# Graph network kernel: adjacency scatters dealt anew over the stages, with one completion count per virtual tile

**Profile.** The page is one execution under the profiler, slowest core; times in us unless marked ns, Lnnn a source line. Parts: engine busy times, 40 slices in busy tenths (PEclk is TensorE's granted clock), DMA queues, the critical chain, the costliest instruction groups (busy, mean ns, idle before and its releaser), DMA issues. The chain is left out here.

```text
span 8982.4 us, 152361 instructions
## 1 busy us (share of the span) xinstructions
PE 6684.9 (74%) x40123; PEld 5145.7 (57%) x40123; DVE 5006.0 (56%) x17909; ACT 3105.0 (35%) x8333; POOL 4321.3 (48%) x4382
## 2 busy tenths in 40 slices
PE   6347777599552999999999957766367776677775
PEld 4247777577441666666666646555255554277775
DVE  3557777566645444444444456666655555644444
ACT  1035544488321000000000046666266664133332
POOL 0367777477765000000000147777177775077775
PEclk9556656799775999999999955555555555866555
DMA  3679888433100555555555522222322223222223
GB/s 105 91 190 282 279 279 278 107 87 86 39 1 28 187 188 191 187 187 186 191 188 188 179 50 55 54 53 54 37 54 54 54 54 46 118 52 52 52 52 51
DMA packets 611629, 1048.13 MB, mean 117 GB/s; under 512 B 197092, under 2 KB 440404, under 8 KB 575954
## 3 DMA queue, kind: packets, MB, share of 16 engines
q1 hardware_dynamic: 412834, 743.13, 26.0%
q0 software_dynamic: 151584, 282.98, 13.9%
q10 hardware_dynamic: 46480, 13.69, 1.0%
HBM read 851.64 MB, written 187.79 MB: 116 GB/s over the span
## 5 line engine op out<-in xcount | busy, mean ns | idle before, releaser
L1877 PE MATMUL ps_o<-hop_parts,hop_adj 128*128 128x384 bf16 x12985 | 2153.9, 326 | 159.4 <-ACT hop_parts L1903 159.4
L1877 PEld LDWEIGHTS ps_o<-hop_parts,hop_adj 128*128 128x128 bf16 x12985 | 1271.0, 98 | 1002.1 <-issue 157.1
L1910 POOL TENSOR_TENSOR a_d<-hop_norm,minus_half 128x1 f32<-128x1 f32 x49 | 44.4, 907 | 2264.6 <-DVE hop_norm L1959 2264.6
L2134 POOL DMA_INDIRECT g2p_got<-table_g,src_idx x832 | 820.0, 986 | 428.4 <-issue 221.5
L1521 POOL DMA_INDIRECT r_got<-table_r,rel_idx x832 | 809.2, 973 | 431.4 <-issue 213.3
L2134 POOL DMA_INDIRECT g1p_got<-table_g,src_idx x832 | 817.1, 982 | 320.6 <-issue 234.9
L797 POOL DMA_INDIRECT adj_dram<-t_val,t_idx x782 | 827.7, 1058 | 295.8 <-issue 252.7
L1125 POOL DMA_INDIRECT a_got<-table_vq,src_idx x832 | 804.0, 966 | 338.7 <-issue 237.4
L1009 ACT COPY g1w_t<-ps_t 128x512 f32<-128x512 f32 x5 | 2.9, 585 | 2280.5 <-PE ps_t L993 2280.5
L2285 DVE TENSOR_TENSOR gat_sums<-gat_sums,ps_o 128x132 f32 (+1 forms) x1560 | 454.2, 291 | 381.3 <-issue 374.7
L2177 PE MATMUL ps_o<-g2p_weighted,g2p_hot 128*128 128x129 f32 x1664 | 497.9, 454 | 150.4 <-DVEq L2313 130.1
(11 more groups left out here) (520 smaller groups left out, 14007.9 us busy)
## 6 DMA issues: line engine op xcount, KB each, us to landing
hop_adj<-adj_dram SPq DMA_DIRECT2D x265, 1568.0 KB, 6.8
adj_dram<-zeros SPq DMA_DIRECT2D x53, 1568.0 KB
acc<-key_dram SPq DMA_DIRECT2D x208, 256.0 KB, 4.4
rows_dram<-a_got SPq DMA_DIRECT2D x208, 256.0 KB, 4.4
v_rows<-rows_dram SPq DMA_DIRECT2D x208, 256.0 KB
table_r<-rel_o SPq DMA_DIRECT2D x50, 512.0 KB, 2.6
a_got<-table_vq,src_idx POOLq DMA_INDIRECT x832
g1p_got<-table_g,src_idx POOLq DMA_INDIRECT x832
```

Of the source, the lines that this page charges most:

```text
L1877: last = pe.matmul(bank(at), adj[slot][:, s * P:(s + 1) * P], rows(hop, s), start=(s == 0), stop=(s == TILES - 1 and extra))
L2134: pool.indirect_dma_start(got[:, j % STEPS, u, :], None, table, bass.IndirectOffsetOnAxis(ap=m.src_idx[:, c:c + 1], axis=0)).then_inc(s_ga ...
```

**Starting point.**

| | before |
|---|---|
| time, median of 3 | 8971.96 us |
| profiled execution, own time | 8983.9 us |
| its span | 8982.4 us |
| PE / PEld busy | 6684.9 / 5145.7 us |
| DVE / ACT / POOL busy | 5006.0 / 3105.0 / 4321.3 us |
| scatters (line 797), 782 of them | 827.7 us busy, mean 1058 ns |
| first and last scatter start | 1693.1, 2867.3 us |
| first work of the hops' block | 2887.31 us |

**Computes.**

```python
# layer 0: attention over edges, then
out = segment_sum(v[src] * attn, dst).reshape(N, HID) @ oW + ob
x = layer_norm(x + out, ln1_g, ln1_b)
h = gelu(layer_norm(x @ f1W + f1b, lnf_g, lnf_b)) @ f2W + f2b
x = layer_norm(x + h, ln2_g, ln2_b)
# then x = layernorm(x_in + x)
# layer 1: APPNP, K = 5 hops over the normalised adjacency
for _ in range(K):
    agg = segment_sum(norm * h[row], col)
    h = (1.0 - ALPHA) * agg + ALPHA * x
```

**Change tried.** One semaphore counts the scatters of each group of 256 columns (768 to 781 in the last), and Sync waits for group k just before it loads virtual tile k in the first hop. Pool's program in the hops' block begins with a call for all scatters that are left. The numbers asked for in front are: value pass 484, projection 34, ln1 and ln2 5 + 3 + 21 each, feed forward 13 ahead of the first power and 17 behind each, ln_l0 8 + 5 + 12. In the layer norms the scatters now stand ahead of each of the two powers and behind the second.

```diff
-                                m.t_val[:, c:c + 1], None).then_inc(m.s_scatter, 16)
+                                m.t_val[:, c:c + 1], None).then_inc(m.s_scatter[c // (2 * P)], 16)
...
-    m.s_scatter = ctx.enter_context(nc.semaphore("edges_scattered"))
+    m.s_scatter = [ctx.enter_context(nc.semaphore(f"edges_scattered{k}")) for k in range(XT)]
...
             @block.gpsimd
             def _(pool):
-                scatter_edges(m, pool, scatter[0])
                 for k, at in enumerate(halves):
+                    scatter_edges(m, pool, scatter[k])
                     pool.wait_ge(s_var, k + 1)
                     pool.tensor_tensor(rstd[:, at], var[:, at], m.minus_half[:, at], ALU.pow).then_inc(s_rstd, 1)
-                scatter_edges(m, pool, scatter[1])
+                scatter_edges(m, pool, scatter[2])
...
             @block.gpsimd
             def _(pool):
+                scatter_edges(m, pool, 13)
                 for i in range(NT // B):
...
-    value_pass(nc, sem, m, "v0", H0, 494)
+    value_pass(nc, sem, m, "v0", H0, 484)
...
-    project_rows(nc, sem, m, "oproj", normalised, m.w_o[:, :], residual, scatter=24)
-    layer_norm(nc, sem, m, "ln1", m.own[:, :, :], m.g_ln1[:, :], m.b_ln1[:, :], scatter=(16, 14))
+    project_rows(nc, sem, m, "oproj", normalised, m.w_o[:, :], residual, scatter=34)
+    layer_norm(nc, sem, m, "ln1", m.own[:, :, :], m.g_ln1[:, :], m.b_ln1[:, :], scatter=(5, 3, 21))
     feed_forward(nc, sem, m, m.own, m.own)
-    layer_norm(nc, sem, m, "ln2", m.own[:, :, :], m.g_ln2[:, :], m.b_ln2[:, :], scatter=(16, 14))
-    layer_norm(nc, sem, m, "ln_l0", m.X[:, :, :], add=m.own[:, :, :], scatter=(18, SCH))
+    layer_norm(nc, sem, m, "ln2", m.own[:, :, :], m.g_ln2[:, :], m.b_ln2[:, :], scatter=(5, 3, 21))
+    layer_norm(nc, sem, m, "ln_l0", m.X[:, :, :], add=m.own[:, :, :], scatter=(8, 5, 12))
...
-                sp.wait_ge(m.s_scatter, 16 * SCH)
                 for hop in range(HOPS):
                     first = hop * VT
                     for k in range(XT):
+                        if hop == 0:
+                            sp.wait_ge(m.s_scatter[k], 16 * min(2 * P, SCH - k * 2 * P))
                         load(TILES + k, first + k, 0)
...
             @block.gpsimd
             def _(pool):
+                scatter_edges(m, pool, SCH)
                 for t in range(TILES):
```

More of the change, by code:

```diff
@@ L1011, in _, with layer_norm @@
                 in_rounds(NT // B, 2, body)
-def layer_norm(nc, sem, m, tag, rows, gain=None, shift=None, add=None, scatter=(0, 0)):
+def layer_norm(nc, sem, m, tag, rows, gain=None, shift=None, add=None, scatter=(0, 0, 0)):
     s_var, s_rstd = sem(tag + "_variance"), sem(tag + "_rstd")
```

**After the run.** About level: a run takes 0.35% less time than it did.

| | before | after |
|---|---|---|
| median of 8 runs | 8971.79 us (8965.90 to 8984.04) | 8943.11 us (8934.58 to 8947.95) |
| ratio to before | | 0.9965, 95% interval 0.9954 to 0.9976 |
| profiled execution, own time / span | 8983.9 / 8982.4 us | 8947.2 / 8945.7 us |
| DVE / POOL busy | 5006.0 / 4321.3 us | 5002.6 / 4306.4 us |
| last scatter starts | 2867.31 us | 2842.86 us |

By the medians the kernel is 28.7 us (0.32%) faster; the ratio in the table is that of the means of the runs, whose difference is 31.2 us (0.35%), with 21.5 to 41 us as its interval.

What follows compares the result with a forecast made beforehand. Pool's scatter issue, 1.27 us each, was taken to bound nearly every block where the change acts. The terms -12.7 + 13 - 1.3 + 2 - 1.3 - 14 gave -14 us, so 8958 us, range 8947 to 8973.

Steps and rivals of the forecast that it cites:

- value pass: End of the value pass, where Pool finishes last: ten fewer scatters save 12.7 us.
- projection: Output projection behind the value pass, balanced between Pool and DVE: ten more scatters make Pool last and add about 13 us.
- feed forward: Ahead of the feed forward's first power: 13 scatters, 16.5 us, fill Pool's idle 18.40 us; 2 us of delay allowed.
- last layer norm: Last layer norm before the hops: 23 scatters instead of 34 move Pool's end forward by 14 us.
- The layer norms with gain: ln1 and ln2: the first power comes earlier, but Pool's last scatter sets the end; one scatter less wins 1.3 us each.
- the four counts release nothing: Wait ahead of the first adjacency load: already over, so four counts in place of one release nothing.
- the hops themselves, and all behind them, stay: The hops' block and everything after it: no change in time.

**Why the prediction was right in its mechanism and wrong in its range.**

The prediction summed -12.7 (value pass), +13 (projection), -1.3 (ln1), +2 (feed forward), -1.3 (ln2) and -14 (last layer norm) to -14 us and gave 8958 us, from 8947 to 8973. Measured were 8943.11 us, -28.7.

**The main cause of the gain that the stages show** is the scatters taken out of the last layer norm into an idle slot of Pool in front of the feed forward. Pool's stream of scatters, with the landing of its last one, sets when the hops may begin. With 23 scatters instead of 34, that norm and the clearing block behind it took 61.3 us for 76.0. The kernel before with 13 scatters moved from that norm to the head of the feed forward, and nothing else, was 14.1 us faster (ratio 0.9984, 0.9975 to 0.9993). This term was forecast at 14 and measured at 14.7 us. It is half of the 28.7 us; most of the other half is in none of the changed stages, as told below. The feed forward gave back 3.0 us for the 2 forecast: its first power waited for the 13 scatters and came 1.3 us later in the stage. Four traces without the 13 have 264.8 to 267.9 us for this stage and four with them 267.3 to 269.5, so its size is known to about 2 us only.

**The value pass and the projection cancel**, as forecast. The ten scatters moved from one to the other alone left the time as it was (8969.88 us against 8970.34). The projection's term, +13, was measured at +13.2 us. The value pass was put at -12.7 and came to -16.0 in this pair of traces. Traces of this stage differ by as much from one kernel to the next: in four with 484 scatters it took 666.7 to 669.7 us, in four with 494 it took 680.0 to 685.2; the means differ by 14.6 us. So the term was right within what the traces can tell.

The prediction left out that a scatter can meet DVE's last wide addition. In the trace before, the addition starts at 2351.27 and takes 7.66 us, and the scatter beside it is

```profile
2351.36 8.41 POOL L797 DMA_INDIRECT adj_dram<-t_val,t_idx  x1 [0.30 <-issue]
```

where 0.97 us is usual. In the trace after, Pool was through 2.4 us before that addition began. That this lengthened the gain is not shown: in the three other traces with 484 scatters one took 8.22 to 8.35 us beside the addition, and the stage took 666.7, 668.4 and 669.7 us, for 667.2 in the trace after. The Trainium skill, on the page "SBUF — State Buffer", section "SBUF: two separate sides", has the port pair that DVE and GpSimd share as an exclusive lock, which a DVE instruction with two inputs in SBUF holds for its whole length against a GpSimd instruction that reads SBUF. The trace agrees: 8.41 us of scatter over 7.66 us of addition.

**The layer norms with gain** were put at -1.3 each, for one scatter less, and came to -2.3 and -2.2. The powers do come earlier, and DVE is done earlier, but its wait before the next block grows from 7.41 to 17.54 us. The rest, about 1 us, is contention: with the earlier powers alone and 30 scatters as before, the scatters of ln1 took 38.1 us of Pool for 39.1, the longest 3.27 for 4.12, and the norm 0.9 us less.

**That the four counts release nothing** was right as far as runs can tell: with them alone the time was 8967.53 us against 8970.34 (ratio 0.9996, 0.9987 to 1.0005). The changed kernel has no scatter left for the hops' block, so the waits are over before they are reached.

**The step that failed** is "the hops themselves, and all behind them, stay", a term put at nothing, taken together with a range only 11 us wide below the forecast. The hops did stay (2260.3 and 2259.9 us). The changed stages sum to -19.0 us, which would have been 8953 us and within the range. But the stretches with the same work were 17.7 us shorter in the trace after: 6.6 us ahead of the first scatter, 0.4 us in the hops and 10.7 us behind them.

Part of this is the draw of one trace. The time to the first scatter was 1693.1 us in the trace before and 1684.2 to 1686.5 us in all seven others. It is not all: the medians, less disturbed by such a draw, differ by 28.7 us, and the interval of the ratio begins at 21.5 us. And 19 us is the most that the dealing shows, not the least: with the old dealing and four counts the changed stages took 1187.7 us for the 1194.2 before, with the new dealing and a single count 1174.9 for 1175.2. By these four traces the dealing is worth 12 to 19 us there, and the forecast of 14 lies in it.

What remains, 9 to 16 us, is open. The dealing with a single count was 22.2 us faster than before (13 to 30 by its interval). The kernel with the earlier powers alone was 11.4 us faster (2 to 18 by its interval), with 2 to 3 us in its norms. Behind the hops' last load the four kernels with the new split of the layer norms took 3818.7 to 3830.3 us and the four without it 3826.4 to 3834.8, on the same instructions of DVE. This points at the program text of the norms, but the two groups overlap and each kernel has one trace. With runs of one kernel up to 22 us apart, and no run that held the untouched stages still, no cause can be named; another layout of the programs is a guess that was not tried.

**What to carry to other kernels.**

Where every stage ends with all engines meeting, a filler stream on one engine is priced by the stage's last engine: 13 items cost 2 to 3 us in front of a stage with slack, and ten cost 13 us in a balanced one, so deal them by the idle time in front of each meeting, not evenly. Giving the other engine its input sooner shortened a stage by 1 us only, as the filler still decided its end. When a gain of a few tenths of a per cent of the whole is forecast, the spread of the untouched rest belongs in the range.

**What the runs showed of the hardware.**

The very last scatter lands late. This is the answer of the trace after for the last three scatters (columns: duration ns min/median/max, first and last start):

```profile
L797 POOL DMA_INDIRECT adj_dram<-t_val,t_idx x3: 963/967/967, 2840.3 to 2842.9; - x3
...
DMA to landing us min/median/max: 2.1/2.1/13.5
```

And this is the scatter that stood in the same place, before the clearing block, when ten more were still to come:

```profile
L797 POOL DMA_INDIRECT adj_dram<-t_val,t_idx x1: 968/968/968, 2825.3 to 2825.3; - x1
...
DMA to landing us min/median/max: 2.1/2.1/2.1
```

The difference of landings, 11.4 us, is the difference of the distances to the first work of the hops (18.9 and 7.5 us). With the four counts alone the very last scatter landed in 12.3 us, and the distance was 18.1 us. This fits a meeting of engines that comes only when Pool's scatters have landed. The very last column differs from all others in that 96 of its 128 indices point at neighbouring spare cells; that this makes it slow was not tried. Moving it alone to an earlier stage would be the test.

Pool's issue of a scatter takes longer beside DVE's wide two-input operations: 8.41 us beside an addition of 7.66 us, 3.0 to 4.1 us beside operations of 3.5 us, and 1.70 us beside the row preparation of the hops with its operations of 1.08 us, for 0.97 us alone. Beside the scaling of the rows with one input (line 1051) it stays at 0.97 to 0.98 us.
